# A DLRM tower with a CIN on 8 cores: constants as bytes, w0 and w1 issued later, weights rounded in another order

### Which function is being tuned?

```python
e = stack([tbl_f[ids[:, f]] for f in range(32)], axis=1)     # 1024 x 32 x 32
def cin(x0, filters):                                       # two layers of 128
    prev, outs = x0, []
    for W in filters:                                       # filter_0: 1024 x 128, filter_1: 4096 x 128
        z = einsum('bhd,bmd->bhmd', x0, prev)
        cur = relu(einsum('bpd,pn->bnd', z.reshape(b, h * m, d), W[0]))
        prev = cur
        outs.append(cur)
    return sum(concatenate(outs, axis=1), axis=-1)          # 1024 x 256
h = concatenate([cin(e, (filter_0, filter_1)), dense_ctx], axis=1)
h = relu(h @ W_top1 + b_top1)
h = relu(h @ W_top2 + b_top2)
y = h @ W_top3
```

### What was edited?

The constants (0 and 1 alone) are stored and loaded as bytes; ScalarE turns them into two float tiles. ScalarE issues w0 when the row numbers have landed, ahead of which it now runs its first activation. SyncE issues all of w1: five groups when the first gathers have landed, three after the spread of chunk 1. The high and low parts of the first groups of w1 are made later in the programs of ScalarE and VectorE.

```diff
--- before.py
+++ after.py
@@ -33,6 +33,7 @@
 F32 = mybir.dt.float32
 F32R = mybir.dt.float32r
 I32 = mybir.dt.int32
+U8 = mybir.dt.uint8
 
 P = 128
 NCORES = 8
@@ -61,7 +62,7 @@
 WARM = 20
 FIRST_WARM = 5
 KEEP_WARM = (4, 2, 1)
-F1_EARLY = 3
+F1_EARLY, F1_FIRST = 3, 5
 F1_POOL = (3, 4, 5, 6, 7)
 F1_AT = {4: 0, 5: 2, 6: 9, 7: 12}
 
@@ -156,20 +157,21 @@
 
         w1_raw = sb("w1_raw", [P, F, N])
         w0_raw = sb("w0_raw", [P, 2 * TILES0 + 1, N])
-        consts_raw = sb("consts_raw", [P, C_ALL])
-        rounded = sb("rounded", [P, C_IDENT], F32R)
+        consts_raw = sb("consts_raw", [P, C_ALL], U8)
+        rounded = sb("rounded", [P, C_ROW], F32R)
+        fixed = sb("fixed", [P, C_ALL - C_ROW])
         f1h = sb("f1h", [P, F, N], F32R)
         f1l = sb("f1l", [P, F, N], F32R)
         f0h = sb("f0h", [P, TILES0, N], F32R)
         f0l = sb("f0l", [P, TILES0, N], F32R)
         f16 = sb("f16", [P, N], F32R)
-        ident = consts_raw[:, C_IDENT:C_ALL]
-        row_of_col = consts_raw[:, C_ROW + HEAD_ROWS - GATHERS:C_ROW + HEAD_ROWS]
+        ident = fixed[:, C_IDENT - C_ROW:]
+        row_of_col = fixed[:, HEAD_ROWS - GATHERS:HEAD_ROWS]
 
         def head_row(c):
 
-            at = C_ROW + (LAST - 1 - c) * GATHERS
-            return consts_raw[:, at:at + HEAD_ROWS]
+            at = (LAST - 1 - c) * GATHERS
+            return fixed[:, at:at + HEAD_ROWS]
 
         w0a, w0b, w16 = w0_raw[:, 0:TILES0], w0_raw[:, TILES0:2 * TILES0], w0_raw[:, 2 * TILES0]
 
@@ -295,10 +297,13 @@
             sp.dma_start(rows_sb[:], rows).then_inc(rows_in, 16)
             sp.dma_start(consts_raw[:], consts).then_inc(const_in, 16)
             sp.wait_ge(gathered[0], 16 * GATHERS)
-            for g in f1_order[F1_EARLY:]:
+            for g in f1_order[:F1_FIRST]:
                 sp.dma_start(w1_raw[:, w1_group(g)], w1[:, w1_group(g)]).then_inc(f1_in[g], 16)
             for c in range(1, CHUNKS):
                 spread(c)
+                if c == 1:
+                    for g in f1_order[F1_FIRST:]:
+                        sp.dma_start(w1_raw[:, w1_group(g)], w1[:, w1_group(g)]).then_inc(f1_in[g], 16)
                 if c == 2:
                     load_tower()
             sp.wait_ge(y_ready, 1)
@@ -494,26 +499,24 @@
                     elif i == LAST_KEEP:
                         keep_turned_z1()
 
+            act.wait_ge(zeros, 1)
+
+            nc.scalar.activation(y_sb[:], emb_h[0:1, 0:BC].bitcast(F32), ACT.Relu).then_inc(functions_in, 1)
+            act.wait_ge(rows_in, 16)
             act.dma_start(w0_raw[:], w0).then_inc(f0_in, 16)
-            for g in f1_order[:F1_EARLY]:
-                act.dma_start(w1_raw[:, w1_group(g)], w1[:, w1_group(g)]).then_inc(f1_in[g], 16)
-            act.wait_ge(zeros, 1)
-
-            nc.scalar.activation(y_sb[:], emb_h[0:1, 0:BC].bitcast(F32), ACT.Relu).then_inc(functions_in, 1)
 
             def high_f1(n):
                 hs = w1_group(f1_order[n])
                 act.wait_ge(f1_in[f1_order[n]], 16)
                 nc.scalar.activation(f1h[:, hs], w1_raw[:, hs], ACT.Copy).then_inc(f1_hi, 1)
 
+            act.wait_ge(const_in, 16)
+            nc.scalar.activation(rounded[:], consts_raw[:, 0:C_ROW], ACT.Copy).then_inc(consts_ready, 1)
+            nc.scalar.activation(fixed[:], consts_raw[:, C_ROW:C_ALL], ACT.Copy).then_inc(consts_ready, 1)
             act.wait_ge(f0_in, 16)
             nc.scalar.activation(f16[:], w16, ACT.Copy).then_inc(f0_hi, 1)
             act.wait_ge(f0_sum, 1)
             nc.scalar.activation(f0h[:], w0a, ACT.Copy).then_inc(f0_hi, 1)
-            act.wait_ge(const_in, 16)
-            nc.scalar.activation(rounded[:], consts_raw[:, 0:C_IDENT], ACT.Copy).then_inc(consts_ready, 1)
-            for n in range(2):
-                high_f1(n)
             act.wait_ge(functions_in, 1)
             act.wait_ge(warmed, 1)
             act.wait_ge(gathered[0], 16 * GATHERS)
@@ -529,14 +532,15 @@
                 round_tile(0, item)
             round_16(0)
             keep_ecol(0)
-            for n in range(2, F1_EARLY):
+            for n in range(2):
                 high_f1(n)
             round_tile(1, 0)
             round_c0(0)
             for item in range(1, TILES0):
                 round_tile(1, item)
             round_16(1)
-            high_f1(F1_EARLY)
+            for n in range(2, F1_EARLY + 1):
+                high_f1(n)
             for c in range(CHUNKS):
                 iteration(c)
 
@@ -695,7 +699,6 @@
                 nc.vector.tensor_tensor(f1l[:, hs], w1_raw[:, hs], f1h[:, hs].bitcast(F32),
                                         ALU.subtract).then_inc(f1_lo, 1)
 
-            low_f1(0)
             dve.wait_ge(warmed, 1)
             dve.wait_ge(gathered[0], 16 * GATHERS)
             for k in (2, 3):
@@ -708,7 +711,6 @@
                 own = (slice(k * F, (k + 1) * F), slice(k * P, (k + 1) * P))
                 nc.vector.tensor_tensor(emb_l[own], emb[k * F:(k + 1) * F, 0], emb_h[own].bitcast(F32),
                                         ALU.subtract).then_inc(first_dve, 1)
-            low_f1(1)
             for item in range(TILES0):
                 product(0, item)
             product(1, 0)
@@ -717,9 +719,11 @@
                 if item not in POOL_LO[0]:
                     sub(0, item)
             lo_16(0)
+            low_f1(0)
             for item in range(1, TILES0):
                 product(1, item)
             low_c0(0)
+            low_f1(1)
             product_16(1)
             for item in range(TILES0):
                 if item not in POOL_LO[1]:
@@ -852,7 +856,7 @@
                 one = pe.matmul(ring[:, n % RING], emb_h[:, 0:P], emb_h[:], start=True, stop=True)
             one.then_inc(warmed, 1)
 
-            pe.wait_ge(consts_ready, 1)
+            pe.wait_ge(consts_ready, 2)
             pe.wait_ge(first_act, 2)
             pe.wait_ge(first_dve, 2)
             places = [SPREADS - 1, *range(SPREADS - 1)]
@@ -924,7 +928,7 @@
 
 def layout_constants():
 
-    out = np.zeros((P, C_ALL), np.float32)
+    out = np.zeros((P, C_ALL), np.uint8)
     k, col = np.arange(P)[:, None], np.arange(P)[None, :]
     takes = [(col // SHIFTS + t * SHIFTS + col % SHIFTS) % F for t in range(TILES0)]
     takes += [(col + 16 * x) % F for x in range(2)] + [col // SHIFTS]
```

More of the change, by code:

```diff
@@ L495, in iteration @@
                         keep_turned_z1()
-            act.dma_start(w0_raw[:], w0).then_inc(f0_in, 16)
-            for g in f1_order[:F1_EARLY]:
-                act.dma_start(w1_raw[:, w1_group(g)], w1[:, w1_group(g)]).then_inc(f1_in[g], 16)
             act.wait_ge(zeros, 1)
             nc.scalar.activation(y_sb[:], emb_h[0:1, 0:BC].bitcast(F32), ACT.Relu).then_inc(functions_in, 1)
+            act.wait_ge(rows_in, 16)
+            act.dma_start(w0_raw[:], w0).then_inc(f0_in, 16)
             def high_f1(n):
```

### What did one profiled run look like?

How to read it: one execution, slowest core, us unless ns; L and a number is a source line. 1 busy time by engine, 2 the same in 40 slices (tenths; PEclk the granted TensorE clock), 3 DMA queues, 4 the chain that set the end, 5 groups by cost and what they waited for, 6 DMA issues and landing times. The chain is left out here.

```text
span 284.2 us, 3843 instructions; the slowest of 8 cores (278.0 to 284.2 us)
## 1 busy us (share of the span) xinstructions
PE 252.2 (89%) x1021; PEld 193.6 (68%) x1021; DVE 244.2 (86%) x583; ACT 204.2 (72%) x678; POOL 209.0 (74%) x131
## 2 busy tenths in 40 slices
PE   7279969998589899996999699995999999999987
PEld 6157747786367668874688468873688768868575
DVE  1359999979978999899797999999888999699991
ACT  2429895899338886986579685995579987997721
POOL 0754849994947859993699757994889959979830
PEclk9959988999959999996898979996899999999999
DMA  6471626920061000610053001610044000000000
GB/s 149 136 181 38 218 66 170 224 65 0 23 200 64 2 5 21 217 48 0 19 155 114 2 3 23 200 63 0 6 118 149 13 0 2 0 2 0 1 2 0
DMA packets 12586, 19.19 MB, mean 68 GB/s; under 512 B 1682, under 2 KB 4628, under 8 KB 12564
## 3 DMA queue, kind: packets, MB, share of 16 engines
q1 hardware_dynamic: 10964, 17.04, 19.8%
q10 hardware_dynamic: 576, 1.38, 1.9%
q0 software_dynamic: 1024, 0.53, 1.8%
HBM read 18.02 MB, written 0.92 MB: 67 GB/s over the span
## 5 line engine op out<-in xcount | busy, mean ns | idle before, releaser
L336 POOL TENSOR_TENSOR acc_pool<-acc_pool,scaled_t 128x1024 f32<-128x1024 f32 (+2 forms) x63 | 122.7, 1953 | 37.1 <-ACT scaled_t L461 35.0
L624 DVE SCALAR_TENSOR_TENSOR acc_dve<-ring,ecol,acc_dve 128x128 f32<-128x128 f32 x448 | 124.2, 341 | 17.5 <-PE ring L815 16.2
L461 ACT ACTIVATE scaled_t<-ring,ecol 128x128 f32<-128x128 f32 x384 | 112.4, 394 | 35.9 <-PE ring L815 35.7
L813 PE MATMUL ring<-f1l,c0h 128*128 128x512 f32 x256 | 108.0, 422 | 13.9 <-DVE acc_dve L624 13.7
L814 PE MATMUL ring<-f1h,c0h 128*128 128x512 f32 x256 | 105.3, 411 | 0.0
L815 PE MATMUL ring<-f1h,c0l 128*128 128x512 f32 x256 | 105.1, 411 | 0.0
L813 PEld LDWEIGHTS ring<-f1l,c0h 128*128 128x128 f32 x256 | 50.9, 199 | 35.4 <-DVE acc_dve L624 18.4
L815 PEld LDWEIGHTS ring<-f1h,c0l 128*128 128x128 f32 x256 | 51.0, 199 | 12.1
L814 PEld LDWEIGHTS ring<-f1h,c0h 128*128 128x128 f32 x256 | 51.1, 200 | 10.9
L568 DVE TENSOR_TENSOR prod<-eshift,e 128x512 f32<-128x512 f32 x28 | 44.7, 1598 | 0.5 <-DMA eshift<-scratch 0.5
L461 ACT ACTIVATE acc_pool<-ring,ecol 128x128 f32<-128x128 f32 x128 | 41.7, 402 | 3.1 <-PE ring L815 2.5
(11 more groups left out here) (110 smaller groups left out, 183.8 us busy)
## 6 DMA issues: line engine op xcount, KB each, us to landing
eshift<-scratch SPq DMA_DIRECT2D x28, 256.0 KB, 4.6
e<-scratch SPq DMA_DIRECT2D x21, 256.0 KB, 3.8
w_raw<-in_w SPq DMA_DIRECT2D x5, 256.0 KB, 5.2
scratch<-emb SPq DMA_DIRECT2D x14, 64.0 KB
w_raw<-in_w ACTq DMA_DIRECT2D x3, 256.0 KB, 8.6
w_raw<-in_wt SPq DMA_DIRECT2D x1, 768.0 KB
w_raw<-in_w ACTq DMA_DIRECT2D x1, 576.0 KB, 6.3
consts_raw<-in_consts SPq DMA_DIRECT2D x1, 538.0 KB, 8.4
```

The lines of the kernel that those rows point to most:

```text
L336: nc.gpsimd.tensor_tensor(s, s, scaled_t[:, at % SUMS, 0:len(banks), first:], ALU.add).then_inc(pool_added, 1)
L461: one = nc.scalar.activation(into, ring[:, bank, x * N:(x + 1) * N], ACT.Copy, scale=ecol[:, c, k * F + h + x:k * F + h + x + 1])
L624: nc.vector.scalar_tensor_tensor(out=acc, in0=t, scalar=e, in1=acc, op0=ALU.mult, op1=ALU.add).then_inc(mac_done, 1)
L813: pe.matmul(o, ch, f1l[:, h:h + HPB], start=True, stop=False)
```

### How long did it take before?

| what | value |
|---|---|
| median of 3 runs | 285.95 us |
| the profiled execution | 285.96 us; span of its slowest core 284.2 us |
| spans of the 8 cores | 278.0 to 284.2 us |
| busy share of the span: PE, DVE, ACT, POOL | 89%, 86%, 72%, 74% |
| costliest TensorE lines (L813, L814, L815) | 108.0, 105.3, 105.1 us busy |
| warm-up matmuls on TensorE (L852, x20) | 1.46 to 8.80 us |
| a group of w1 issued by SyncE (L299): issue to landing | 5.2 us median, 3.2 to 5.6 |
| w0 and the constants: issue to landing | 6.3 us (576 KB), 8.4 us (538 KB) |
| subtraction of the rounded part of one group of w1 on VectorE (L695) | 0.69 us |
| VectorE busy from 40 to 50 us | 9.94 of 10 us |

### What did the forecast say?

A dense stage of matmuls, VectorE accumulations and ScalarE scalings after the first embeddings was taken to set the end; -4.0 (embeddings) - 0.8 (clock) + 1.0 (moved work) + 1.3 (stall) = -2.5 us, giving 283.4 us, range 281.0 to 286.3.

### Faster or slower?

The kernel now needs 1.2% more time.

The changed kernel takes 289.81 us (median of 4 runs, 289.62 to 291.22) against 286.26 us for the kernel before, run beside it (median of 4): a ratio of 1.012, 95% interval 1.007 to 1.018. It is slower by 3.5 us. The profiled execution took 289.62 us; its slowest core is now core 5.

What follows compares the result with a forecast made beforehand.

Steps and rivals of the forecast that it cites:

- with 5.2 us to land the sixth group is there near 31: Late w1 groups: issued after the spread of chunk 1, about 26.5 us, the sixth lands near 31 us.
- stalls some 4 us: ScalarE, in program order, reaches the rounding of the sixth w1 group at about 27 us and waits some 4 us.
- e16: Tile filled by the last two loads of chunk 1's spread, 256 KB each, which VectorE needs for the sixteenth shift; not a run.
- The price of the wait: Dense stage: of ScalarE's 4 us stall, 1.3 us counted as lost; VectorE paces the stretch and ScalarE has gaps later.
- the ring: Six banks of PSUM between the engines: they let TensorE run on while ScalarE stalls 4 us; a 7 us stall fills them.
- strongest way to the other side: Late groups land near 34 us behind the spread's 1.8 MB, ScalarE stalls 7 us, TensorE stops: 287 us; slower 0.12.
- The gain at the start: Preamble: rows at about 3.3 us, embeddings at about 11.5 instead of 15.47, 4.0 us off; TensorE's clock adds 0.8 us.
- TensorE's clock: TensorE's idle gap before the first embeddings: under 4 us, so the clock may stay at 2.4 GHz; 0.8 us gained.
- roundings moved into the dense start: Two roundings (1.13 us on ScalarE) and two subtractions (0.69 us each on VectorE) enter the dense start; 1.0 us lost.
- its wait term: The part of the sum for ScalarE's stall at the sixth w1 group: 1.3 us lost.

### Why was the prediction wrong?

The prediction forecast 283.4 us, 2.5 us faster; the kernel took 289.81 us, 3.5 us slower than the 286.26 measured beside it.

**Main cause.** The last three groups of w1, now issued behind the spread of chunk 1 (the seven loads that bring its embeddings back from the scratch in DRAM), took 10.6 us to land instead of 5.2. ScalarE met the sixth of them early in its program and stood still for 11.6 us (10.0 to 11.6 over the cores), with VectorE (8.88 us) and TensorE (8.44 us) behind it. Two kernels that each remove or move only this wait show that it is the cause: with all groups issued ahead of the spread it took 285.31 us, and with every transfer as it is but ScalarE's rounding of that group moved from behind bank 2 to behind bank 9 (and of the seventh from behind bank 9 to behind bank 11) it took 284.71 us.

**The step that failed: "with 5.2 us to land the sixth group is there near 31", so ScalarE "stalls some 4 us".** The group was there at 36.4, and ScalarE reached it at 24.8, not "about 27"; that is the 11.6 us. (The prediction's own terms, an issue at 26.5 and 5.2 us to land, give 31.7.) The 5.2 us were measured on groups that had SyncE's queue to themselves. Here the last two loads of the spread, of 256 KB each into the tile e16, stood ahead, and these run on about four of the sixteen DMA engines: 97 GB/s at a share of 0.27, or 4.3 engines. The sixth group is complete when its semaphore has counted sixteen landings. Twelve of them came within 5.2 us of its issue, as forecast; the last four came at 35.86 to 36.39, right behind the four that completed the second e16 load (35.23 to 35.76). With the groups just ahead of e16 they landed in 6.2 us on the slowest core, and the kernel took 286.00 us. With the two dimensions of chunk 1's e16 loads exchanged, so that all engines carry them (the rows then land on other partitions, and the output is another one), the groups landed in 7.7 us on the slowest core and the kernel stood at 0.997 of before instead of 1.012. So at least the 2.9 us between 7.7 and 10.6 are the four engines; why the group's last four landings took 7.7 us there, when twelve were in after 5.5, stays open.

The tail was to be seen in the kernel before. Its windows (stretch; busy us of PE, PEld, DVE, ACT, POOL with instructions; granted clock, DMA share, GB/s) show it behind its own spread:

```profile
33.00:36.00 3.00, 3.00 (x15) 2.31 (x14) 3.00 (x9) 3.00 (x11) 2.72 (x3) 1.00 0.32 102
36.00:39.00 3.00, 2.40 (x11) 1.69 (x10) 3.00 (x6) 3.00 (x12) 1.67 (x2) 1.00 0.27 93
```

About 100 GB/s at a share near 0.3, for 6 us, is again 4 to 5 engines; a transfer issued there would have had to wait for it. The Trainium skill has a rule for this: by the page DMA: Bandwidth & Descriptors, section "Why a DMA increments its semaphore by 16 and not by 1", a transfer issued by SyncE or ScalarE uses the largest number of engines, 16 at most, that divides the slowest dimension of both its patterns, and each of these engines adds its own 1 to the semaphore once its part has landed. For e16, whose outermost dimension is 4 copies, that is 4 engines; the trace agrees (a share of 0.27 of 16, and four late counts for each load), and so does the run with the dimensions exchanged.

**The price of the wait.** Of the forecast 4 us of wait 1.3 us were to be lost, because the ring lets TensorE run on. At 11.6 us the ring was long full. Against the kernel without the wait, 4.5 us of the 11.6 reached the end, 3.2 more than forecast. The prediction's own strongest way to the other side, a wait of 7 us behind the spread's 1.8 MB and 287 us, named this wait, but put it down to the bytes, sized it too small, and gave "slower" a chance of 0.12.

**The gain at the start held.** It was forecast as 4.0 us at the first embeddings and 0.8 us from TensorE's clock. The row numbers landed at 2.65 us instead of 3.3. Between the two slowest cores the embeddings came 5.7 us sooner, but in the mean over the cores 3.6 us (13.4 to 9.7). From there to ScalarE's copy of the turned embeddings of chunk 0 it took 7.8 us before and 6.9 now, so that this copy came 4.6 us sooner (21.2 to 16.6). The clock is part of that, on five cores of eight. TensorE's wait after its warm-up on the slowest core of each kernel, before and changed:

```profile
16.21 0.77 PE L862 MATMUL misc<-emb_h,rounded 128*128 128x512 f32 x1 [7.42 <-ACT emb_h L521]
10.49 0.47 PE L866 MATMUL misc<-emb_h,rounded 128*128 128x512 f32 x1 [1.65 <-ACT emb_h L524]
```

On the five cores where TensorE stood still for 1.4 to 1.7 us the granted clock stayed at 1.00 (2.4 GHz) from 8 to 16 us. On the other three it stood still for 2.4 to 2.7 us, the clock was 0.79 in that stretch (0.50 to 0.59 from 12 to 14 us), and the copy came at 17.3 to 17.6 us instead of 15.9 to 16.4.

**A second step failed that the first one hid:** that this lead, less 1.0 us of roundings moved into the dense start, would reach the end. With the wait removed (all eight groups ahead of the spread), 5.1 us of lead at that copy (21.2 to 16.1, means over the cores) became a gain of 0.34%, about 1.0 us. The forecast without its wait term is 3.8 us of gain, so 2.8 us are missing; with the 3.2 us of the wait they make the distance of 6.0 us between -2.5 and +3.5. In chunk 0 VectorE also waits for e16 of chunk 1. In that kernel its first load was issued at 25.97 us, 1.3 us sooner than before, and its second had landed at 37.2 against 38.1 before (means over the cores). With the e16 loads on all engines as well, no core waited for them, and the kernel reached 0.987 of before, 3.8 us. So 2.8 us of the lead were lost at the spread of chunk 1. How much the moved roundings cost wasn't tried.

### What carries over to other kernels?

A landing time measured in one place of a queue is not a price: look at what is issued ahead of the transfer, over how many DMA engines each of those loads runs, and when the slowest of these is done. Work on data that comes late belongs near its first use in the engine's program, not where it happened to be ready; here bank 20 was the first to use what was rounded behind bank 2, and rounding it behind bank 9 was worth 5.1 us. And a sooner start is worth only what the next load of the same chain lets through.

### What did the runs show of the hardware?

- The order of two dimensions of a load of 128 rows of 2 KB changed how many DMA engines carried it: 97 GB/s at a share of 0.27 with 4 outermost, and no such tail with 32 outermost.
- A load on all engines behind two such loads had twelve of its sixteen counts within 5.2 us of its issue and the last four after 10.0 to 10.6 us.
- 32 KB of row numbers took 6.5 us from issue to landing beside w0, three groups of w1 and 538 KB of constants on the two queues, and 1.8 us beside 134.5 KB of constants alone.
- DMA issues in ScalarE's program ran ahead of it: the first of three was issued at 22.10 us, while the scaling that stands before it ran from 23.48 to 24.65.
- TensorE's granted clock fell to 0.50 (1.2 GHz) while it stood still behind the ring (window 32 to 36 us), but gaps of 1.4 to 1.7 us after the warm-up left it at 1.00 on five cores, while after gaps of 2.4 to 2.7 us it fell to 0.50 to 0.59 (window 12 to 14 us) on the other three.
